# A new order of work in the readout between an attention layer and the experts

### What does this kernel compute?

```python
def _L1_xattn_ref(hidden_states, memory_tokens, memory_mask):
    scores = jnp.einsum('bsd,bmd->bsm', hidden_states, memory_tokens) * scale
    scores = jnp.where(memory_mask[:, None, :], scores, neg_inf)
    attn = jax.nn.softmax(scores, axis=-1)
    readout = jnp.einsum('bsm,bmd->bsd', attn, memory_tokens)
    return jnp.where(valid_b[:, None, None], readout, jnp.zeros_like(readout))

def _L1_ffn_ref(...):
    shared = sigmoid(h @ shared_expert_gate_w.T) * ((silu(h @ shared_gate_w.T) * (h @ shared_up_w.T)) @ shared_down_w.T)
    probs = jax.nn.softmax(h @ router_w.T, axis=-1)
    top_vals, top_idx = lax.top_k(probs, 8)
    comb = scatter(top_vals / top_vals.sum(-1))
    # for each expert e, with its weights wgu, wd:
        g, u = jnp.split(h @ wgu.T, 2, axis=-1)
        acc = acc + (jax.nn.silu(g) * u) @ wd.T * comb[:, e]
    return acc + shared
...
x = _layernorm(x + _L1_xattn_ref(x, ctx_2048, mask_BxS2_bk0))
x = _layernorm(x + _L1_ffn_ref(x, ...))
```

### Which lines change?

It changes only the order of calls in the programs of three engines. On TensorE the second group's first half is turned ahead of the first group's scores; the first gate and up product is divided: its up part (`which=(1,)`, into bank M) runs ahead of the second group's turning for the router, its gate part (`which=(0,)`, into bank T0, which counts `s_gu`) behind that and ahead of the second group's logits. On ScalarE the copy of that first half comes ahead of the first exponentials, and the cast of the high parts (`group_high`) ahead of the logits' copy. On VectorE the addition of the readout is divided by halves, the second group's first half is added ahead of the first group's `shift`, and `group_low(1)` comes ahead of `select(1)`.

```diff
--- before.py
+++ after.py
@@ -909,9 +909,9 @@
 
             def readout():
                 start(MOES["moe1"])
+                pair_tokens(XATTN1, "xt_ps", "xt_sb", X_BANKS, 1, 0)
                 weights(0)
-                for h in range(2):
-                    pair_tokens(XATTN1, "xt_ps", "xt_sb", X_BANKS, 1, h)
+                pair_tokens(XATTN1, "xt_ps", "xt_sb", X_BANKS, 1, 1)
                 weightsT(0)
                 weights(1)
                 weightsT(1)
@@ -919,14 +919,14 @@
                 normalised(0)
                 for h in range(2):
                     pair_tokens(ROUTE1, "rt_ps", "rt_sb", RT_BANKS, 0, h)
+                group_high(0)
                 group_logits(0)
-                group_high(0)
                 normalised(1)
                 group_exp(0)
                 for h in range(2):
                     pair_tokens(ROUTE1, "rt_ps", "rt_sb", RT_BANKS, 1, h)
+                group_high(1)
                 group_logits(1)
-                group_high(1)
                 group_exp(1)
 
             walk(turn, act, start, rule, experts, readout=readout)
@@ -1421,17 +1421,21 @@
                 wait(dve, XATTN1, "mxr", g, 1)
                 dve.tensor_scalar(mx8[:, 1, group(g)], mx8[:, 0, group(g)], -1.0 / 16, None, ALU.mult).then_inc(sems["mx"], 1)
 
-            def read_and_add(g):
+            def rescale(g):
                 wait(dve, XATTN1, "exp", g, 1)
                 dve.reciprocal(rc8[:, 1, group(g)], rc8[:, 0, group(g)]).then_inc(sems["rec"], 1)
                 wait(dve, XATTN1, "rec", g, 1)
                 dve.tensor_tensor(rc8[:, 2, group(g)], rc8[:, 1, group(g)], VALID[:, group(g)], ALU.mult).then_inc(sems["rv"], 1)
+
+            def added(g, h):
                 wait(dve, XATTN1, "rv", g, 1)
-                for b_ in range(GB):
-                    wait(dve, XATTN1, "pr_ps", g, b_ // 2 + 1)
+                wait(dve, XATTN1, "pr_ps", g, h + 1)
+                for b_ in (2 * h, 2 * h + 1):
                     n, bank = GB * g + b_, READ_BANKS[g][b_ // 2]
                     dve.scalar_tensor_tensor(X[:, n, :], in0=bank[:, b_ % 2 * D:b_ % 2 * D + D], scalar=rc8[:, 2, n:n + 1],
                                              in1=X[:, n, :], op0=ALU.mult, op1=ALU.add).then_inc(sems["z_sb"], 1)
+
+            def statistics(g):
                 for b_ in range(GB):
                     wait(dve, XATTN1, "z_sb", g, b_ + 1)
                     dve.bn_stats(bst8[:, GB * g + b_, :], X[:, GB * g + b_, :]).then_inc(sems["bst"], 1)
@@ -1465,9 +1469,15 @@
                 split(1, 1, 1)
                 low(1, 1, 1)
                 maximum(1)
-                read_and_add(0)
+                rescale(0)
+                added(0, 0)
+                added(0, 1)
+                statistics(0)
+                rescale(1)
+                added(1, 0)
                 shift(0)
-                read_and_add(1)
+                added(1, 1)
+                statistics(1)
                 group_bits(0)
                 group_low(0)
                 shift(1)
@@ -1475,8 +1485,8 @@
                 select(RULE1, 0)
                 combine(RULE1, 0)
                 group_bits(1)
+                group_low(1)
                 select(RULE1, 1)
-                group_low(1)
                 shared_gate(RULE1, 1)
                 combine(RULE1, 1)
 
@@ -1984,9 +1994,9 @@
                     residual(rt[0], 0)
                     residual(rt[0], 1)
 
-            def tokensT(g, banks, done):
-
-                for h in range(2):
+            def tokensT(g, banks, done, halves=(0, 1)):
+
+                for h in halves:
                     wait(pe, *done, GB * g + 2 * h + 2)
                     bank = banks[g][h].rearrange("p (k b t) -> p k b t", k=KC, b=2)
                     for b_ in range(2):
@@ -2040,8 +2050,11 @@
                     ins.then_inc(sems["rt_ps"], 1)
 
             def readout():
+                wait(pe, ATTN1, "sub", NB)
+                for ins in tokensT(1, X_BANKS, (ATTN1, "x_out", 0), halves=(0,)):
+                    ins.then_inc(sems["xt_ps"], 1)
                 scores(0)
-                for ins in tokensT(1, X_BANKS, (ATTN1, "x_out", 0)):
+                for ins in tokensT(1, X_BANKS, (ATTN1, "x_out", 0), halves=(1,)):
                     ins.then_inc(sems["xt_ps"], 1)
                 weightsT(0)
                 scores(1)
@@ -2051,12 +2064,13 @@
                 route(0)
                 group_logits(0)
                 residual(ROUTE1, 1)
-                route(1)
-                group_logits(1)
                 gate_up = stages(MOES["moe1"])[0]
                 wait(pe, ROUTE1, "ht", 0, 1)
                 wait(pe, ROUTE1, "ht_h", 0, 1)
-                gate_up(0, MOES["moe1"]["u0"], 0, 0)
+                gate_up(0, MOES["moe1"]["u0"], 0, 0, which=(1,))
+                route(1)
+                gate_up(0, MOES["moe1"]["u0"], 0, 0, which=(0,))
+                group_logits(1)
 
             walk(turn, pe, start, rule, experts, early=early, readout=readout)
 
```

### Where does the old version spend its time?

How to read it: one execution, slowest core, us unless ns; L and a number is a source line. 1 busy time by engine, 2 the same in 40 slices (tenths; PEclk the granted TensorE clock), 3 DMA queues, 4 the chain that set the end, 5 groups by cost and what they waited for, 6 DMA issues and landing times.

```text
span 749.9 us, 15698 instructions
## 1 busy us (share of the span) xinstructions
PE 681.1 (91%) x5692; PEld 554.4 (74%) x5692; DVE 537.7 (72%) x1089; ACT 317.6 (42%) x603; POOL 85.6 (11%) x126
## 2 busy tenths in 40 slices
PE   6999999989999889995788669999999999999994
PEld 4777778877777568882454547888888888888884
DVE  2687667767888766767687575677777777777776
ACT  2444456653553543432555453334333333333331
POOL 0000111112443410001243110000000000000001
PEclk9999999999999999998999988999999999999998
DMA  8500000000000004301000102243334433443321
GB/s 291 203 2 2 1 2 23 23 2 2 1 2 2 1 3 127 99 28 43 1 2 1 43 1 59 57 124 99 98 101 125 117 98 98 113 119 110 98 77 56
DMA packets 19329, 46.01 MB, mean 61 GB/s; under 512 B 2949, under 2 KB 7173, under 8 KB 19278
## 3 DMA queue, kind: packets, MB, share of 16 engines
q1 hardware_dynamic: 19278, 45.31, 20.5%
HBM read 43.96 MB, written 1.35 MB: 60 GB/s over the span
## 4 chain that ended last, share of the span: by engine, by line
PE 76%; DVE 12%; ACT 5%; issue 4%; DMA 1%; POOL 1%; SPq 0%; DVEq 0%; ACTq 0%; POOLq 0%
PE T L1491 26%; PE S L1491 23%; PE OB L1491 13%; PE M L1491 10%; ACT PT L686 2%; DVE fm L1034 1%; ACT mv L629 1%; PE S L1666 1%; DVE X L1336 1%; PE OB L1697 1%; DVE mxp L1134 1%; DVE moved L1143 1%; DVE OU L1159 1%; DVE bst L1343 1%; DMA w_o<-in_w_o 1%
## 5 line engine op out<-in xcount | busy, mean ns | idle before, releaser
L757 ACT ACTIVATE hidh<-PT 128x512 fp32r<-128x512 f32 x82 | 52.1, 635 | 116.3 <-DVE PT L1313 116.3
L1491 PE MATMUL S<-blkl,hidh 128*128 128x256 f32 x328 | 93.3, 284 | 2.7 <-DVE hidl L1318 2.7
L1491 PE MATMUL S<-blkh,hidh 128*128 128x256 f32 x328 | 92.8, 283 | 0.0
L1491 PE MATMUL S<-blkh,hidl 128*128 128x256 f32 x328 | 92.8, 283 | 0.0
L763 ACT ACTIVATE SM<-T 128x512 f32<-128x512 f32 x82 | 49.1, 598 | 101.1 <-PE T L1491 101.1
L1491 PEld LDWEIGHTS S<-blkl,hidh 128*128 128x128 f32 x328 | 62.5, 191 | 7.0 <-ACT hidh L757 3.1
L1134 DVE TENSOR_REDUCE mxp<-S 128x8 f32<-128x1024 f32 x48 | 56.6, 1221 | 15.2 <-PE S L1491 15.2
L1491 PEld LDWEIGHTS S<-blkh,hidh 128*128 128x128 f32 x328 | 62.6, 191 | 3.7 <-issue 0.2
L1491 PE MATMUL T<-HTl,blkh 128*128 128x512 f32 x164 | 65.1, 397 | 0.0
L1491 PE MATMUL T<-HTh,blkl 128*128 128x512 f32 x164 | 65.1, 397 | 0.0
L1491 PE MATMUL T<-HTh,blkh 128*128 128x512 f32 x164 | 65.0, 396 | 0.0
(11 more groups left out here) (261 smaller groups left out, 1493.6 us busy)
## 6 DMA issues: line engine op xcount, KB each, us to landing
PR<-route_w SPq DMA_DIRECT2D x62, 256.0 KB, 3.8
blk<-in_blocks SPq DMA_DIRECT2D x41, 384.0 KB, 4.0
PR<-route_w SPq DMA_DIRECT2D x6, 512.0 KB, 4.0
CTXT<-in_ctxT SPq DMA_DIRECT2D x1, 1024.0 KB, 8.4
CTX<-in_ctx SPq DMA_DIRECT2D x1, 1024.0 KB, 11.9
out<-X SPq DMA_DIRECT2D x4, 256.0 KB, 2.2
X<-in_x SPq DMA_DIRECT2D x1, 768.0 KB, 6.6
w_qk<-in_w_qk SPq DMA_DIRECT2D x2, 256.0 KB, 3.9
```

The lines of the kernel that those rows point to most:

```text
L757: act.activation(hidh[half][:, :], hidm[half][:, :], ACT.Copy).then_inc(s_hh, 1)
L1491: return pe.matmul(out_, lhsT, rhs, start=start, stop=stop, **kw)
```

### How fast was the old version?

| | before |
|---|---|
| median of 3 runs | 750.96 us (750.44 to 755.4) |
| the profiled execution's own time | 751.8 us |
| its span | 749.9 us |
| TensorE (PE) busy | 681.1 us, 91% of the span |
| VectorE (DVE) busy | 537.7 us, 72% |
| ScalarE (ACT) busy | 317.6 us, 42% |
| mean granted TensorE clock | 0.981 of full speed |
| readout, by the chain of waits | 421 to 455 us of the span |

### What happened to the run time?

Faster: a run takes 0.56% less time than it did.

The changed kernel takes 747.04 us (median of 13 runs, 741.68 to 753.32) against 751.03 us before (median of 13 in the same sessions). The ratio of the runs is 0.9944, with a 95% interval of 0.9922 to 0.9965: faster, by 0.35 to 0.78%. The profiled execution took 747.07 us, its span is 745.2 us, its mean granted clock 0.980 (0.981 before).

A forecast was written before the change was run, and what follows sets the result against it. Almost all of the kernel was taken as TensorE work, but the readout as a serial chain where order decides. The terms -0.5 - 1.7 - 2.0 + 0.2 + 0.4 = -3.6 us gave 747.3 us, range 744.2 to 750.2.

The forecast's parts named there:

- the clock: Readout: if TensorE's filled gap keeps 2.4 GHz instead of 1.2, about 4 us back; counted half, 2 us.
- its two costs: Added to the sum: 0.2 us for the delayed first shift and 0.4 us for TensorE waiting at the first broadcast.
- The product goes into TensorE's idle time: Around the second group's turning: up product fills the idle 1.5 us, gate product part of 0.7 us; gain 1.4 to 2.0 us.
- The cast of HTh out of the second normalising's way: ScalarE: the 0.94 us cast no longer precedes the second group's normalising; counted 0.5 us, as its shift still follows a subtraction.
- The early turning for nothing: First half's turning ahead of the scores delays them some 0.5 us, takes about as much copy from behind them; zero.
- The first shift 0.2 us later: VectorE: the earlier addition of the second group delays the first group's shift, a cost of 0.2 us.
- A new wait at the first broadcast: TensorE arrives before ScalarE's table load and first silu: about 0.8 us given back, counted half, as the clock must hold.
- The way to the other side: Turning queued behind a slow up product (2.67 us), later logits and routing weights, broadcast wait, longer slow spell: 752 us.

### Why the prediction came out right, and which of its steps did not

The forecast was 747.3 us, in a range of 744.2 to 750.2; the kernel takes 747.04 us, a ratio of 0.9944 (0.9922 to 0.9965). The main cause of the gain is two orders together: on TensorE the first half's gate and up product no longer stands behind the second group's logits, and on VectorE HTl of the second group (the low part of its tokens) is made ahead of the second selection of experts. With these two orders alone, in the old kernel, the ratio was 0.9947 (0.9919 to 0.9975). With the first alone it was 0.9989 (0.9967 to 1.0012), and with the change whole but for the second 1.0002 (0.9971 to 1.0032), an interval that lies clear of the change's own. With the change whole but for the first it was 0.9974 (0.9947 to 1.0000), which overlaps the change's; so for the first the times alone do not decide. The second order alone, in the old kernel, was not run.

The traces say more. The changed stage runs from the start of the last attention output product to the start of the third expert unit's up product; it took 41.94 us before and 39.05 after. Its part from the first logits on is set out here. "Slow" is what TensorE's slow clock added: each slow piece less the same piece at full clock in another trace (sixteen matmuls of logits 1.98 us, six of a product 1.40, the residual 0.86, eight turnings 0.87, and 2.41 for the second turning of the old order up to the logits). The last column is an estimate by this, as at full clock the waits can shift a little.

| kernel | first logits to stage end, us | slow, us | without it, us |
|---|---|---|---|
| before | 21.89 | 3.97 | 17.9 |
| one more up product in the gap, nothing moved | 20.80 | 3.24 | 17.6 |
| the division alone | 22.47 | 4.85 | 17.6 |
| the change with the VectorE order put back | 19.31 | 1.54 | 17.8 |
| the change without the division | 17.03 | 0 | 17.0 |
| the two orders alone | 17.59 | 1.71 | 15.9 |
| the change without the early turning | 18.88 | 3.18 | 15.7 |
| the change | 18.96 | 3.28 | 15.7 |

Only the kernels that have both orders come down to 15.7 to 15.9. The change without the division is 0.9 us below the kernel before, so its other orders do bring something by themselves; beside the two they bring no more than 0.2.

That the total fits so well is in part luck. The terms did not come out one by one: the forecast took 2.0 us from the clock and, its two costs set off, 1.6 from the order of work; in this part of the traces it was 0.7 and 2.2, and the stage as a whole gave 2.9 of the forecast 3.6, while the medians differ by 4.0.

Point by point:

- **The product goes into TensorE's idle time: right in kind.** The forecast put 1.4 to 2.0 us on this and 2.0 on the clock, 3.7 together. In the traces of the old and the changed kernel the time from the end of the second logits to the next half's product fell from 5.08 to 0.99 us, and the logits ended 0.62 us later after the stage start: 3.47 us together.
- **What the forecast left out is the condition.** It did not name the VectorE order at all: the next product on TensorE, that of the second half, needs HTl of the second group. With the division alone TensorE waited 3.0 us for it, as VectorE made it behind a selection that itself waits for the logits. A sum made for the division alone would have been wrong by all of it.
- **The clock: the term was too large, in this pair of traces.** The forecast said that a filled gap may keep 2.4 GHz, at half of 4 us. The clock fell in both traces, to 1.2 GHz: for about 10 us (444.3 to 454.5) before and for about 7 (438.7 to 445.5) after, earlier in the stage. It then hit other work: before, the second logits (3.65 us against 1.98), the up part (2.67 against 1.40) and the gate part (1.97 against 1.40), 3.5 us too long in sum; after, the first logits (3.01 against 1.98), the residual (1.81 against 0.86) and the up part (2.56 against 1.40), 3.1 us in sum. The turning adds 0.46 us before and 0.14 after. So the clock gave back about 0.7 us here, and the moved work more than its 1.7. That the filled gap held the clock up no trace shows: after the change it fell in the first logits, ahead of the product that fills the gap.
- **The cast of HTh out of the second normalising's way, 0.5 us: missed in this pair of traces.** The normalising began 23.48 us after the stage start, and 23.34 in the kernel before. The slow first logits, 1.03 us longer than before, took it back, as ScalarE now copies the logits first. In a trace whose clock was full from the first logits on (the change without the division) it began at 22.42 us: 0.9 us of gain, which the clock can take.
- **The early turning for nothing: right as far as the traces go.** The first exponentials began 6.20 us after the stage start instead of 5.74, and the second scores at 8.25 instead of 8.28. Where the clock was slow for 3.4 us at the head of the stage, the first logits began 20.08 to 20.09 us after the stage start in three kernels with the early turning, and 20.05 in two without. With the change whole but for the early turning the ratio was 0.9915 (0.9884 to 0.9946), which overlaps the change's; that trace was 1.14 us shorter ahead of the first logits, at full clock.
- **The first shift 0.2 us later: 0.05 us** (16.34 us after the stage start, 16.29 before).
- **A new wait at the first broadcast, 0.8 us: misplaced.** TensorE waits 0.6 us for ScalarE's last exponential out of the logits' bank, ahead of the second half's product, and only about 0.1 us at the broadcast (0.2 us, for the first silu, in the trace without the early turning). From that product to the stage end it takes 0.58 us more than before.
- **The way to the other side, 752 us:** the slow clock did hit the up product (2.56 us), and the turning did stand behind it, but the logits that follow ran at full clock. What could have undone the gain was another wait, the one for HTl.

What stays open: how much of the gain in the times is the clock's. The mean granted clock was 0.982 over twelve runs of the changed kernel, and 0.979 over 50 runs of the old one in the sessions of the experiments. Within one kernel 0.01 of clock goes with about 4.3 us, by a line through the runs of all the kernels, so an estimate gives the clock about 1.4 of the 4 us; the sessions differ, and the estimate is rough. And each kernel has one trace of its stage, in which the slow spells from the first logits on add up to between 0 and 10 us.

### What carries over to other kernels?

Before a product is moved out of a full stretch, look at what TensorE meets next: with the product gone it comes several microseconds earlier to the following one, and that one's operands must be made earlier too, or the gain turns into a wait. Look on each engine for work that stands behind a wait for the very result that TensorE has just made (here a subtraction behind a selection that waits for the logits) and needs none of it. Compare traces from a common event on, not by spans: here 1.85 of the 4.7 us between two traces lay ahead of the changed stage.

### What did the runs show of the hardware?

The granted clock fell at different points and for different times. From the first logits to the stage end it was at 0.50 for about 10 us before, about 7 with the change, about 3.4 with the division and the earlier subtraction alone, and not at all with all but the division. The program is not what decides this: the old kernel, the one with the division alone and the one with an extra up product have the same TensorE program up to the first logits and through them, and those sixteen matmuls took 1.98, 2.88 and 3.65 us. The Trainium skill, "TensorE: Matmul & The Clock Gate", Part 1, says that the monitor behind the clock runs free of the kernel's start, so that the point at which the clock changes varies between runs. The traces agree in that: of eight traces whose kernels have the same program up to that point, the output product at the stage start took 1.15 us in two, and 1.43 to 2.07 us in six.

The clock also fell where TensorE had no long gap: before, at 444.3 us, after waits of 0.8 and 1.5 us with short work between them. During the long waits of 3.0 and 3.2 us, in the two kernels where the subtraction stands behind the selection but the product is divided, it fell as well, and the six matmuls behind each took 2.93 us.

The times scatter with the clock: the changed kernel's runs at a mean clock of 0.985 to 0.987 have spans of 739.8 to 743.6 us, those at 0.980 of 744.8 to 747.9 us. The change's gain, 4 us, is as large as that difference, and needed many runs to be seen.
